# Eight of fifty result gathers moved to the main loop's end, and a merge that runs four tiles ahead

## The diff under test

Of the small batch's 50 result gathers, 42 stay ahead of the main loop. Four are issued right behind the loop, before the waits for the table stores and the gather of first rows, and four right behind that gather. VectorE's wait for all 50 stays where it was, before the first merge. `MERGED_AHEAD` goes from 3 to 4: VectorE merges tiles 0 to 3 before the first sum, and later tile n + 4 between the sums of tiles n and n + 1.

```diff
-MERGED_AHEAD = 3
+MERGED_AHEAD = 4
+E_AGG_AT_END = 8
...
             pool.wait_ge(s_e_cnt, E_CNT_DONE)
-            for t in range(NT):
-                pool.indirect_dma_start(agg0[:, t, :], None, early_table,
-                                        bass.IndirectOffsetOnAxis(ap=e_node_at[:, t:t + 1], axis=0)).then_inc(s_e_agg, 16)
+
+            def early_result(tiles):
+                for t in tiles:
+                    pool.indirect_dma_start(agg0[:, t, :], None, early_table,
+                                            bass.IndirectOffsetOnAxis(ap=e_node_at[:, t:t + 1], axis=0)).then_inc(s_e_agg, 16)
+
+            early_result(range(NT - E_AGG_AT_END))
...
-
+            early_result(range(NT - E_AGG_AT_END, NT - E_AGG_AT_END // 2))
             for h in range(2):
                 pool.wait_ge(s_tab[h], 16 + 16 * (len(GROUPS_OF_ROUNDS) - 1) * BODIES)
             pool.wait_ge(s_tab_end[0], 16 + 16 * BODIES)
             pool.indirect_dma_start(first_rows, None, table[0:FIX0, :],
                                     bass.IndirectOffsetOnAxis(ap=first_at[:, :], axis=0)).then_inc(s_first, 16)
+            early_result(range(NT - E_AGG_AT_END // 2, NT))
```

## The program it belongs to

```python
neighbors = x[dst]
h = relu(neighbors @ fc_w + fc_b)
aggregated = maximum(segment_max(h, src, num_segments=6250), 0.0)
y = concatenate([x, aggregated], axis=1) @ weights_matrix
out = layernorm(x + y)            # over the 256 features, eps 1e-5
```

## The kernel as it stood

| What | us |
|---|---|
| median of 3 runs (lowest to highest) | 1307.92 (1307.33 to 1308.98) |
| the profiled execution's own time | 1309.6 |
| its span | 1307.8 |
| GpSimd (POOL) busy | 876.6 (67%) |
| VectorE (DVE) busy | 820.1 (63%) |
| small batch's result gathers (L510): first and last start | 310.0, 372.4 |
| main table's result gathers (L539): first and last start | 1220.9, 1283.5 |

### Profiler output for the unedited kernel

The page is one execution under the profiler, slowest core; times in us unless marked ns, Lnnn a source line. Parts: engine busy times, 40 slices in busy tenths (PEclk is TensorE's granted clock), DMA queues, the critical chain, the costliest instruction groups (busy, mean ns, idle before and its releaser), DMA issues. The chain is left out here.

```text
span 1307.8 us, 10634 instructions
## 1 busy us (share of the span) xinstructions
PE 342.4 (26%) x1872; PEld 230.0 (18%) x1872; DVE 820.1 (63%) x1925; ACT 243.0 (19%) x729; POOL 876.6 (67%) x902
## 2 busy tenths in 40 slices
PE   4772111112402112112211211221122122112586
PEld 3561111111201011101101110110111011011354
DVE  7977999998315555554555555455555545556586
ACT  2443886601100000000000000000000000000155
POOL 0005777743777777777777777777777777777572
PEclk9996555555555555555555555555555555555699
DMA  8424555552446666666666666666666666666354
GB/s 223 128 63 131 190 187 179 175 176 84 134 136 212 214 200 224 208 213 217 204 226 199 221 210 216 217 215 217 205 223 202 224 208 215 216 216 217 107 180 154
DMA packets 86007, 248.07 MB, mean 190 GB/s; under 512 B 19319, under 2 KB 27233, under 8 KB 85982
## 3 DMA queue, kind: packets, MB, share of 16 engines
q0 software_dynamic: 42592, 116.32, 31.3%
q1 hardware_dynamic: 43076, 131.09, 27.4%
q10 hardware_dynamic: 314, 0.40, 0.1%
HBM read 131.19 MB, written 116.55 MB: 189 GB/s over the span
## 5 line engine op out<-in xcount | busy, mean ns | idle before, releaser
L521 POOL DMA_INDIRECT ring<-h_rows,nbr_now x660 | 636.1, 964 | 201.1 <-issue 195.6
L1255 DVE SCALAR_TENSOR_TENSOR runmax<-runmax,same_now,ring 128x256 f32<-128x256 f32 x660 | 321.4, 487 | 406.6 <-DMA ring<-h_rows,nbr_now 389.0
L683 PE MATMUL tp<-hot_i,hot_p 128*128 128x50 bf16 x660 | 35.5, 219 | 597.2 <-DVE hot_i L1232 597.2
L501 POOL DMA_INDIRECT ring<-h_rows,e_sorted x125 | 136.8, 1095 | 58.2 <-issue 36.6
L683 PEld LDWEIGHTS tp<-hot_i,hot_p 128*128 128x128 bf16 x660 | 29.5, 118 | 628.0 <-DVE hot_i L1232 628.0
L895 DVE TENSOR_TENSOR base<-base 128x256 f32<-128x256 f32 (+8 forms) x329 | 123.5, 375 | 4.9
L896 DVE TENSOR_TENSOR base<-base 128x256 f32<-128x256 f32 (+8 forms) x329 | 122.2, 372 | 0.0
L571 ACT COPY xt<-xt_ps 128x250 f32<-128x250 f32 x150 | 55.0, 367 | 336.7 <-PE xt_ps L545 281.4
L660 PE MATMUL mm_ps<-w_cat,xt 128*125 128x256 f32 x200 | 103.5, 671 | 23.0 <-ACT xt L571 23.0
L1230 DVE TENSOR_TENSOR hot_p<-bp,node_p 128x1920 bf16<-128x1920 f32 x44 | 94.8, 2154 | 4.2 <-issue 3.1
L813 ACT COPY nbr_now<-nbr 128x15 int32 (+1 forms) x44 | 8.9, 204 | 457.7 <-DVE runmax L1255 444.7
(11 more groups left out here) (167 smaller groups left out, 530.9 us busy)
## 6 DMA issues: line engine op xcount, KB each, us to landing
running_max<-runmax SPq DMA_DIRECT2D x132, 512.0 KB
running_max<-runmax SPq DMA_DIRECT2D x44, 384.0 KB, 3.4
early_running_max<-runmax SPq DMA_DIRECT2D x24, 640.0 KB, 3.5
ring<-h_rows,nbr_now POOLq DMA_INDIRECT x660, 3.1
x_again<-in_x SPq DMA_DIRECT2D x50, 125.0 KB
agg<-in_x SPq DMA_DIRECT2D x10, 560.0 KB
out_y<-base SPq DMA_DIRECT2D x10, 560.0 KB
h_rows<-runmax SPq DMA_DIRECT2D x9, 560.0 KB
```

The costliest lines, as they stand in the source:

```text
L501: pool.indirect_dma_start(ring[:, r % E_SLOTS, :], None, h_dram[0:NODES, :], bass.IndirectOffsetOnAxis(ap=e_nbr[:, r:r + 1], axis=0)).then ...
L521: pool.indirect_dma_start(ring[:, h * HR + r, :], None, h_dram, bass.IndirectOffsetOnAxis(ap=nbr_now[:, h, r:r + 1], axis=0)).then_inc(s_r ...
L683: ins = pe.matmul(cnt_ps, hot_p[:, h, r, :], hot_i[:, h, r, :], start=False, stop=False, skip_group_check=True)
L1255: dve.scalar_tensor_tensor(out=runmax[:, slot, :], in0=runmax[:, slot - 1 if slot else 2 * HR - 1, :], scalar=same_now[:, h, r:r + 1], in1 ...
```

## Timing with the edit

The kernel now needs 1.3% less time.

The changed kernel took 1291.78 us (median, 1291.51 to 1292.01) against 1308.39 us (1307.33 to 1308.98) for the kernel before in the same comparison: a ratio of 0.9874, with a 95% interval of 0.9857 to 0.9891. That is 16.6 us less, where the forecast was 9.8 us less. The profiled execution has a span of 1290.0 us, against 1307.8.

What follows compares the result with a forecast made beforehand. The prediction took GpSimd, issuing row gathers one behind another at 1.25 us, to bound the kernel where the change acts first. Its terms: 1307.9 - 10.0 + 1.2 - 1.0 = 1298.1 us, range 1296.2 to 1300.6.

Steps and rivals of the forecast that it cites:

- the loop starts 8 x 1.25 = 10.0 us earlier: Ahead of the main loop: eight gathers fewer, at 1.25 us issue pace each, start and end the loop 10.0 us earlier.
- eight gathers fit GpSimd's two idle gaps at the loop's end: At the loop's end: gaps of 4.64 and 4.78 us take four moved gathers each, charged 1.2 us together.
- a merge four tiles ahead soon meets the gathers' pace: In the tail: removes part of TensorE's 10.1 us merge waits, but result gathers keep 1.25 us pace until 1283.5; credit 1.0 us.
- The forecast of the direction: Whole kernel: faster by over 0.2%, chance 0.96.
- The rival: Loop's end: transfers slow table stores, all 10.0 us return, merges wait; about 1308.5 us; chances 0.03 within 0.2%, 0.01 slower.

## Afterwards

### Why the direction was right and the size wrong

The main cause of the outcome has two parts, and I had sized only one of them. Moving eight gathers out of the stretch ahead of the loop starts the main loop 10 us earlier and costs 1.6 us at its end; letting the merge run four tiles ahead instead of three takes 7.6 us out of the tail. Together that is 16.0 us of the 16.6 measured, where the forecast had 9.8.

- **That the loop starts 8 x 1.25 = 10.0 us earlier was right.** From the small batch's first result gather to the loop's first gather the trace shows 63.65 us before and 53.79 after, 9.86 less. The loop kept its length (835.9 and 835.5 us), a gather every 1.27 us on average. With the gathers moved and the merge left three tiles ahead, the kernel took 1296.62 us against 1306.63 for the kernel before.
- **That eight gathers fit GpSimd's two idle gaps at the loop's end, at a charge of 1.2 us, was nearly right.** From the last loop gather to the first result gather the time grew from 11.31 to 12.88 us, by 1.57. GpSimd had been idle 4.64 and 4.78 us there, and eight gathers at 1.25 us nearly fill both. The first gap cost 0.66 us, where 0.7 were forecast. The second cost 0.91 instead of 0.5: the store of the fix rows, which ends it, took 2.5 us to land instead of 1.7, and GpSimd stood idle 0.38 us beyond its usual 0.30 before the gather that waits for it.
- **That a merge four tiles ahead soon meets the gathers' pace, with a credit of 1.0 us, was the wrong step.** The term measured 7.6 us: the 50 merges took 71.9 us from the first to the last before, and 64.3 after. With the merge depth alone changed, the merges took 63.7 us and the kernel 1297.87 us against 1306.63 for the kernel before. I had looked at the end of the gathers' issue, 1283.5 us, and at TensorE's 10.1 us of waits for merges, and had taken the tail to be close behind the gathers. It was not: the last merge started at 1295.6 us, 12.1 us after the last gather had been issued, of which its landing explains about 2.8. So 9.3 us of lag had built up, and a tail that follows the gathers could take back most of it. In the changed kernel the last merge starts 5.1 us after the last gather's issue.
- **What held the tail was a closed loop between TensorE and VectorE, which no single wait shows.** Product, sum, statistics, merge and the transpose of the merged tile follow one another. With three tiles ahead, a plain turn of 2.59 us carries two tiles, 1.30 us a tile; where VectorE's work for each group of five tiles (scales and aggregated statistics) falls into the loop, three tiles took 4.92 us, and the mean was 1.47 us a tile. In this loop TensorE waited 10.1 us for merges and VectorE's sums 11.2 us for products, each behind the other. With four tiles ahead VectorE's sums waited only 0.4 us for products. With two tiles ahead a turn carried one tile, the merges came 3.59 us apart, and the kernel took 1405.28 us in its one execution; by estimate 53 of the 109 us above three tiles ahead go with a lower TensorE clock. With five it took 1291.23 us, no different from the 1291.78 of four: at 1.31 us a tile the merges nearly keep step with the result gathers, which come every 1.27 us, and VectorE waits for landing rows (12.5 us) instead of for products. That the gathers now set the pace is read from these waits; no run made them faster, and VectorE and TensorE were themselves busy 45.4 and 45.9 of the 51.5 us from 1222 to 1273.5.
- **The forecast of the direction held with its reason.** The rival, in which the moved gathers slow the table stores and all 10 us come back, did not happen: one store took 0.8 us longer to land, and 1.57 us in all came back.

### What to carry to other kernels

When one engine issues gathers back to back ahead of a long stage, moving some of them to where that engine waits later can be worth nearly their full issue time, as far as the later gaps hold them: here 9.9 us of 10.0, with 1.6 paid back. Before crediting a deeper run-ahead, compare when the last input lands with when its consumer starts: here that lag was 9.3 us, and 7.6 came back. Where two engines each wait a little for the other in every tile, follow the chain for one turn and count the tiles it carries, turns with extra work included; here one tile more in flight helped, a second one did not, and one less cost far more.

### What was not expected of the hardware

- With the merge two tiles ahead, TensorE's granted clock stayed at 0.50, the lower of its two levels (1.2 of 2.4 GHz), from 1225 to 1380 us. In a plain turn it waited 1.26 us for the merge and then worked. With four tiles ahead it was at 1.00 from 1222 to 1278 us. In the last 100 us ahead of the tail it was at 0.50 in both, so here it failed to rise. At the lower clock transpose and product on the chain took 2.41 us a tile instead of 1.32: by estimate some 53 of the 109 us between 1405.28 and the 1296.62 us of three tiles ahead. That the waits in the loop kept the clock down is argued from this one execution and not shown. The Trainium skill says in "TensorE: Matmul & The Clock Gate", section "What's actually happening", that the throttled clock is the default and that activity releases it. The trace of this run doesn't contradict it, with 0.50 before the tail and through it.
- Eight more gathers at the loop's end cost little: of their 10.0 us of issue, 1.57 reached the path. They did disturb a store: that of the fix rows, 128 KB, took 2.4 to 2.5 us to land in the four kernels with moved gathers and 1.7 in the two without. The Trainium skill says in "DMA: Bandwidth & Descriptors", section "SWDGE vs HWDGE vs iDMA", that a DMA issued from GpSimd has its descriptors computed by software on that engine. The trace agrees that such a gather occupies GpSimd, for 0.95 us, with 0.30 us more until the next.
